# A longer spacing memset, three tile sends between the last scatters, later padding writes and a moved gate exponential in a fused attention and MoE kernel

**Profiler page.** The page is one execution under the profiler, slowest core; times in us unless marked ns, Lnnn a source line. Parts: engine busy times, 40 slices in busy tenths (PEclk is TensorE's granted clock), DMA queues, the critical chain, the costliest instruction groups (busy, mean ns, idle before and its releaser), DMA issues.

```text
span 417.1 us, 14557 instructions
## 1 busy us (share of the span) xinstructions
PE 401.2 (96%) x3446; PEld 385.9 (93%) x3446; DVE 279.7 (67%) x1674; ACT 324.5 (78%) x832; POOL 314.2 (75%) x605
## 2 busy tenths in 40 slices
PE   8999999999997999999999999999999999999990
PEld 7968899998796999999999999999999999999990
DVE  2444799999999667655555555446766666566664
ACT  1228799999897787888888887888788888888862
POOL 7000288888888888888878787748888888788886
PEclk9999999999999999999999999999999999999997
DMA  8999611111115434544433455533333333334211
GB/s 228 314 401 394 164 45 53 48 50 48 48 48 158 96 104 140 146 124 127 122 110 106 123 159 155 165 103 85 112 92 115 107 107 110 98 88 114 72 34 44
DMA packets 45490, 51.69 MB, mean 124 GB/s; under 512 B 6610, under 2 KB 37074, under 8 KB 45410
## 3 DMA queue, kind: packets, MB, share of 16 engines
q1 hardware_dynamic: 37312, 31.46, 27.5%
q0 software_dynamic: 7728, 18.51, 13.2%
q10 hardware_dynamic: 370, 0.80, 0.6%
HBM read 28.23 MB, written 21.72 MB: 120 GB/s over the span
## 4 chain that ended last, share of the span: by engine, by line
PE 63%; DVE 17%; POOL 8%; issue 8%; DMA 1%; ACT 1%; DVEq 0%; SPq 0%; POOLq 0%
PE bank L878 24%; PE bank L893 23%; POOL r_z L616 5%; POOL out L622 4%; PE bank L695 3%; PE bank L868 3%; DVE x_all L1267 3%; DVE st L1279 2%; DVE lg L1240 2%; DVE masked L1216 2%; PE bank L686 2%; DVE ix L1295 2%; DMA x_all<-x 1%; PE bank L744 1%; PE bank L735 1%
## 5 line engine op out<-in xcount | busy, mean ns | idle before, releaser
L878 PE MATMUL bank<-xT 128*128 128x128 f32 x1136 | 151.2, 276 | 0.0
L893 PE MATMUL bank<-w2T,xT 128*128 x1136 | 150.3, 275 | 0.4 <-DVE yt L1441 0.4
L893 PEld LDWEIGHTS bank<-w2T,xT 128*128 128x128 f32 x1136 | 138.3, 192 | 0.6 <-issue 0.6
L878 PEld LDWEIGHTS bank<-xT 128*128 128x128 f32 x1136 | 138.0, 192 | 0.1
L930 ACT ACTIVATE xT<-w1T,zero_col 128x512 f32 x139 | 100.4, 722 | 40.8 <-issue 37.0
L1441 DVE TENSOR_TENSOR yt<-bank,b_bc 128x128 f32<-128x128 f32 x142 | 41.3, 291 | 92.4 <-PE bank L893 84.3
L622 POOL DMA_INDIRECT out<-xT,xg x71 | 75.6, 1065 | 17.5 <-issue 16.3
L609 POOL DMA_INDIRECT queue<-xT,xg x71 | 72.0, 1013 | 21.0 <-POOL idle L607 17.4
L1071 ACT ACTIVATE xT<-bank 128x512 f32<-128x512 f32 x142 | 82.0, 578 | 2.2 <-PE bank L878 2.2
L588 POOL DMA_INDIRECT queue<-x_all x64 | 62.3, 973 | 12.2 <-issue 7.6
L930 ACT ACTIVATE xT<-bank,one_col 128x128 f32<-128x128 f32 x142 | 52.0, 366 | 8.7 <-PE bank L868 2.8
(11 more groups left out here) (227 smaller groups left out, 722.8 us busy)
## 6 DMA issues: line engine op xcount, KB each, us to landing
xg<-queue SPq DMA_DIRECT2D x71, 129.5 KB, 2.2
xg<-queue SPq DMA_DIRECT2D x71, 67.5 KB, 2.1
x_all<-x SPq DMA_DIRECT2D x16, 256.0 KB, 6.0
xT<-x_t SPq DMA_DIRECT2D x8, 512.0 KB, 10.4
w1r<-w_t SPq DMA_DIRECT2D x8, 256.0 KB, 6.6
w2T<-w_t SPq DMA_DIRECT2D x8, 256.0 KB, 11.4
queue<-xT,xg POOLq DMA_INDIRECT x71, 2.6
out<-xT,xg POOLq DMA_INDIRECT x71, 2.4
```

Source lines behind the costliest of these rows:

```text
L878: last = mm(bank[2 + s][:, h * P:(h + 1) * P], w1c[:, (q - 1) % WR, h * P:(h + 1) * P], xgT[:, s, :], start=True, stop=True)
L893: last = mm(bank[4 + s][:, 0:P], hs[:, s, h, :], w2T[:, bass.ds(e, 1), h, :].rearrange("p a d -> p (a d)"), start=(h == 0), stop=(h == HC ...
```

**Timings so far.**

| | before |
|---|---|
| time of the profiled execution | 418.89 us |
| span of its trace | 417.1 us |
| PE busy | 401.2 us (96%) |
| DVE / ACT / POOL busy | 279.7 / 324.5 / 314.2 us |
| mean granted TensorE clock | 0.994 |
| PE busy, 60 to 80 us (attention) | 20.00 us |
| PE busy, 120 to 140 us (change of phase) | 17.48 us |
| PE busy, 180 to 200 us (experts) | 20.00 us |
| gate exponential on ACT (L1032), one | 0.21 us |

**Reference program.**

```python
x = x + attention(batchnorm(x @ (W_attn + lora).T))   # causal softmax, two projections
x = layernorm(x)                                       # 8192 tokens x 128
probs = softmax(LN(x) @ router_w.T + router_b)
topw, topi = top_k(probs, 2); topw = topw / sum(topw)
y = sum over the 2 experts e: topw_e * (gelu(LN_e(x) @ w1[e].T + b1[e]) @ w2[e].T + b2[e])
out = layernorm(x + y)
```

**Patch.** It does four things. The memset by which GpSimd spaces its scatters writes 3 x 128 columns in place of 2 x 128. The sends of the tiles 0, 1 and 2, with what belongs to them, are put behind the scatters of the batches 29, 30 and 31 and no longer all behind batch 31. ScalarE takes the exponential of the gate between the two logarithms and the exponential of `roots`, no longer ahead of the exponentials of the softmax. SyncE writes the eight blocks of padding rows behind the loads of the tiles 21 to 28, one each, no longer ahead of the loads of the tiles 16, 18 and 20.

```diff
@@ SyncE
-            PADS_AHEAD = {XR: 4, XR + 2: 2, XR + 4: 2}
-            assert sum(PADS_AHEAD.values()) == E
...
-            experts = iter(range(E))
             for j in range(BY_SP, NTILE0):
-                if j == XR:
+                load_rows(j)
+                if j >= NTILE0 - E:
                     sp.wait_ge(s_pad, 1)
                     sp.wait_ge(s_pad2, 1)
-                for _ in range(PADS_AHEAD.get(j, 0)):
-                    pad(next(experts), False)
-                load_rows(j)
+                    pad(j - (NTILE0 - E), False)
@@ GpSimd
             def part_transfers():
 
                 pg.settle()
-                pg.did(pool.memset(idle[:, 0:2, :], 0.0))
+                pg.did(pool.memset(idle[:, 0:3, :], 0.0))
...
+            BETWEEN = 3
             for b in range(NB):
                 scatter(b)
                 if b == NB0:
                     second_pads()
-            for j in range(CARRY_AHEAD):
-                carry(j)
-            for j in range(N1):
+                if b == NB - BETWEEN:
+                    for j in range(CARRY_AHEAD):
+                        carry(j)
+                if b >= NB - BETWEEN:
+                    first_pass(b - (NB - BETWEEN))
+            for j in range(BETWEEN, N1):
                 first_pass(j)
@@ ScalarE
-            def roots(b):
+            def roots(b, gated=None):
...
                 act.activation(lnv[:, s, :, 0], var, ACT.Ln, bias=eps_1[:],
                                scale=1.0 + EPS_FFN).then_inc(s_ln, 1)
+                if gated is not None:
+                    gate(gated)
                 act.wait_ge(s_ln, b + 1)
...
-                if has[4]:
-                    gate(k - 4)
                 if k - 1 == PROLOGUE:
                     copy_w1(E - 1)
                 if has[0]:
                     exponentials(k)
                 if has[2]:
-                    roots(k - 2)
+                    roots(k - 2, k - 4 if has[4] else None)
```

**Outcome.** The kernel now needs 0.9% more time.

The changed kernel takes 423.27 us (median of 4 runs, 422.93 to 423.85) against 419.30 us of the kernel before (418.80 to 419.80): 1.009 times as long, 95% interval 1.0066 to 1.0113. It is about 4 us slower. (The 418.89 us given ahead is the median of the first three of the four runs before. Nine more executions of the changed kernel lie between 421.95 and 424.90 us.) The profiled execution took 423.76 us, with a span of 422.0 us at a mean granted TensorE clock of 0.993.

A forecast was written before the change was run, and what follows sets the result against it. TensorE was taken to bound attention and the expert phase, the VectorE and ScalarE chain only the listing steps and change of phase. The sum was 418.89 - 0.2 = 418.7 us, 8 times in 10 between 417.3 and 420.5.

The forecast's parts named there:

- TensorE bounds attention at 2.82 us a step and the experts at 1.9 us a tile: Attention and expert phase: TensorE repeats without a gap, every 2.82 us a step and 1.9 us a tile.
- The memset of 384 columns takes 0.46 us: GpSimd's scatters: memset 0.46 us against 0.33 us for 256 columns, 0.13 us more each, 7.5 us later after 58.
- The send of tile 2 moves from 151.88 to about 160 us: GpSimd's sends to the ring: tile 2's starts near 160 us, so tile 18 is there near 165.5.
- Moving the gate gives up to 0.2 us and costs nothing: ScalarE's gate exponential fills a wait, freeing at most 0.2 us per step; 0.2 us gained in all, near phase change.
- Tile 16 hardly changes: Ring of 16 tiles: tile 16 hardly moves, because send 0 goes ahead of the last two batches.
- Tile 18 is the tight one: Expert phase: tile 18 there near 165.5, transpose at 167.5, about 1.5 us slack, growing 0.3 us a tile.
- The padding writes come later but still end before tile 29 is needed: SyncE's padding writes: later than before, but ended before tile 29 is needed; no time was charged for them.
- The strongest way to the other side: Memset or transfers a little longer than estimated, tile 18 misses its transpose, TensorE waits some 2 us: 420.7 us; slower, chance 0.24.
- nothing in attention waits for GpSimd: Attention: GpSimd's lateness, 7.5 us after 58 scatters, holds up nothing there; only the ring of 16 tiles waits for it.

**Why the prediction was wrong.**

The prediction was 418.7 us, hardly any difference, with a range up to 420.5; the time was 423.27 us, 1.009 times that of before (1.0066 to 1.0113).

The main cause of the loss is that two parts of the change meet. The longer memset and the moved gate make GpSimd's sends about 8 us late, so the loads that refill the ring of 16 tiles start with less room. In that state SyncE has to issue eight padding writes between the loads of the tiles 21 to 29, at 2.48 us a load and write together, where TensorE uses a tile in 1.9 us. It then waits for the last padding write to land (2.32 us from its issue) before it loads tile 29. With the padding writes put back alone the kernel took 420.36 us, with the memset put back alone 418.96 us, and the padding writes moved alone in the kernel before took 419.28 us against 419.33 us. With the memset alone lengthened in the kernel before it took 420.39 us against 419.82 us. Only with late sends and late writes together does TensorE stand still, 3.06 us between 180 and 200 us.

From tile 25 to tile 29 TensorE lost 3.4 us against the kernel before. No run took away the pace of the pairs and the wait for landing one without the other. An estimate from the trace: without the wait load 29 would have followed the padding write of 187.41 by 1.1 to 1.5 us as the loads before it did, near 188.7 and not at 190.63, so the wait makes up some 2 of these 3.4 us and the pace of the pairs the rest.

Step by step:

- TensorE bounds attention at 2.82 us a step and the experts at 1.9 us a tile, without gaps: right for the kernel before. The step in the changed kernel is 2.82 us too (67.65, 70.47, 73.28), so the freed time of ScalarE brought nothing there.
- The memset of 384 columns takes 0.46 us, so GpSimd is 7.5 us later after 58 scatters: the cause was right, the size was off. The memset took 0.43 us, 0.10 us more than the short one. GpSimd's two scatters of a batch took 2.92 us before, already more than the 2.82 us of a step, so the added time piles up. Lengthened alone, the memset made the send of tile 2 5.8 us later, which is 58 times 0.10 us.
- The send of tile 2 moves from 151.88 to about 160 us: it came at 160.31, but partly by luck: 5.8 us are the memset's, 0.6 us late inputs in that execution, and most of the rest is the gate, which I had not counted.
- Moving the gate gives up to 0.2 us and costs nothing: wrong. The first scatter waits for the first gate, which came 1.8 us later, and with the long memset GpSimd does not catch up before the sends. With the gate put back alone the kernel took 422.03 us in place of 423.27 us.
- Tile 16 hardly changes: right, its slot was freed by a send at 148.05, before at 148.46, and its transpose brought no gap.
- Tile 18 is the tight one, with 1.5 us of slack that grows by 0.3 us a tile: right for tile 18, whose rows VectorE took up at 165.99 for a transpose at 168.54, without a gap. The growth was wrong: it took the sends as the only limit on the loads.
- The padding writes come later but still end before tile 29 is needed: this is the step that failed. It gave SyncE's own time no price, nor the wait for the last write to land. In the changed kernel the pairs took 2.48 us each, the last write landed at 189.73, and load 29 went out at 190.63 for a tile that TensorE, without a gap, would have taken up at 189.7. The trace of the kernel before has the price of the issues, in SyncE's timeline:

```profile
152.04 3.69 SPq L437 DMA_DIRECT2D queue<-pad_rows  x4
156.51 1.54 SPq L444 DMA_DIRECT2D xg<-queue  x2
...
165.96 34.29 SPq L444 DMA_DIRECT2D xg<-queue  x26
```

Four padding writes in 3.69 us are 1.1 us from one to the next, and two loads in 1.54 us are 1.2 us apart. A pair is thus 2.3 us, over the 1.9 us of a tile, and eight pairs use up 3 us of slack. The wait for landing (2.3 us in the changed kernel) makes it 5.5 us, against the 2.4 us at tile 21 that follow from 1.5 us at tile 18 and 0.3 us more a tile. That sum would have shown the stall.

In the kernel before the writes went out between 152 and 165 us, and they held loads back there too: load 21 went out at 167.09, and at 160.19 with the writes alone moved behind it. It cost nothing because there was room, 6.3 us from that load to its transpose (173.43), and because no write stood between the loads behind it: the loads 21 to 28 went out every 1.1 us.

- The strongest way to the other side is tile 18 missing its transpose, for 420.7 us: right in kind, since TensorE does wait for a tile of the ring, but it named the wrong tile and half the size.

The Trainium skill, page "DMA: Bandwidth & Descriptors", section "Anatomy of one DMA — SWDGE (gpsimd) path", says that DMA engines do not wait on semaphores; the wait is on the issuing sequencer. The trace agrees: SyncE stands 1.9 us at its wait for the padding writes, and load 29 stands behind it, though the send that frees its slot had started at 178.41. The same section puts the fixed cost of a transfer issued by GpSimd near 2.0 us, most of it the receipt of the write; the send of tile 5 took 2.85 us from its start to its landing, 1.02 us of it the instruction itself, and no run here separates the receipt.

The long memset also has a cost of another kind, ahead of the expert phase, and here the prediction's step that nothing in attention waits for GpSimd was not quite right: operations of VectorE in a listing step were held, as told in the last section. The kernel before with only the memset lengthened took 420.39 us against 419.82 us, and its tile 29 was transposed 0.36 us later once its inputs are taken off. In the changed kernel this does not add to the rest. Tile 29 waits there for load 29, so without these 0.4 us TensorE would have waited for it as much longer. Whether the held operations are all of it was not settled by a run.

**What to carry to other kernels.**

An engine that only issues transfers has a throughput too: read from its timeline how long one issue takes, add up what stands in its order between two loads, and compare that with the time in which the consumer uses a tile. Work put into such a queue is free where the queue would wait anyway, or where the loads behind it have room and can then catch up, as they did in the kernel before. Spread between the loads it sets their pace instead, and another change that delays the queue's releases takes the room away. When a change makes a trailing engine slower, ask first which ring it feeds and how many tiles of room are left, then what else was moved into the stretch where that room is spent.

**What the runs showed of the hardware.**

Issuing costs SyncE far more than the 0.34 us of the instruction: with the register loads for a computed address (0.27 and 0.15 us) and the steps between, 1.1 to 1.2 us per transfer in this kernel.

An operation of VectorE can be held until GpSimd's indirect transfer ends. In the changed kernel, with GpSimd's row beside it:

```profile
103.07 0.69 DVE L1369 TENSOR_SCALAR tiles_s<-tiles_i 128x32 int32<-128x32 int32 x1
```

```profile
102.81 0.96 POOL L583 DMA_INDIRECT queue<-x_all  x1 [0.16 <-issue]
```

The operation ends at 103.76 and the transfer at 103.77. The same operation in the kernel before:

```profile
102.53 0.18 DVE L1370 TENSOR_SCALAR tiles_s<-tiles_i 128x32 int32<-128x32 int32 x1
```

With the memset put back it took 0.18 us as well, and this listing step was 3.17 us long again instead of 3.51 us. With only the memset lengthened in the kernel before, the operation took 0.28 us and an earlier conversion of the same step 0.51 us in place of 0.15, and the step was 3.41 us long. The Trainium skill, page "SBUF — State Buffer", section "SBUF: two separate sides", says that VectorE in some modes and GpSimd share a port pair that one of them locks for a whole instruction. The end times above agree. By that rule it is the shifted phase of the two engines that costs the time; no run here separates it from other effects of the longer memset.

The loading of the inputs differs by up to 2 us between profiled executions: the same product of attention starts at 69.79 in one kernel and at 71.88 in another whose loads are the same (the changed kernel with the gate put back, and with the three sends behind the last scatter). That is half of the effect measured here, so times inside two traces are compared only after this is taken off.

The change of phase near 133 us was 0.9 and 1.4 us longer from the transpose of tile 1 to that of tile 2 in two of the kernels with the gate in its old place (4.00 and 4.57 us, against 3.13 us before); why was not followed up. Nor was it followed up whether the padding writes in flight make the landing of the loads slower, as the 3.3 us of tile 27 may suggest.
